# A Mamba skip term moved from VectorE to ScalarE and TensorE

**Profile.** One profiled execution on the slowest core, in us unless ns is written; L12 is line 12 of the kernel. 1 busy time (PEld: TensorE's weight loads), 2 busy tenths in 40 slices (PEclk: granted clock), 3 DMA queues, 4 the chain that ended last, 5 costly groups with the idle time before them and its releaser, 6 DMA issues.

```text
span 4650.4 us, 86685 instructions
## 1 busy us (share of the span) xinstructions
PE 4296.5 (92%) x22400; PEld 3631.6 (78%) x22400; DVE 4128.6 (89%) x5136; ACT 3493.5 (75%) x9388; POOL 3822.2 (82%) x3211
## 2 busy tenths in 40 slices
PE   7999999999999999999999999999999999999974
PEld 6878888787878878787887878788787878878753
DVE  6039999999999999999999989999999999999999
ACT  2058877777887777788777878878787887878785
POOL 1048889888888988888898888889888888888887
PEclk9899999999999999999999999999999999999976
DMA  6443343344333334433333444333344333334300
GB/s 237 156 157 127 122 132 119 115 150 140 125 119 132 119 119 150 138 127 119 129 119 122 150 131 131 122 119 123 129 150 129 129 122 122 125 129 150 98 1 5
DMA packets 311109, 585.93 MB, mean 126 GB/s; under 512 B 34736, under 2 KB 34992, under 8 KB 309968
## 3 DMA queue, kind: packets, MB, share of 16 engines
q1 hardware_dynamic: 310480, 578.99, 38.1%
HBM read 562.08 MB, written 16.78 MB: 124 GB/s over the span
## 4 chain that ended last, share of the span: by engine, by line
PE 41%; POOL 19%; issue 17%; DVE 14%; ACT 8%; DVEq 1%; DMA 0%; POOLq 0%; ACTq 0%; SPq 0%
POOL bx L459 14%; PE g L1074 13%; PE m L1175 9%; PE m L1202 9%; DVE hx L860 8%; PE y L1094 5%; DVE pr L869 3%; POOL pr L474 2%; ACT bc L738 2%; ACT hx L605 2%; PE m L1224 1%; PE m L1127 1%; POOL delta L495 1%; PE m L1119 1%; POOL bx L466 1%
## 5 line engine op out<-in xcount | busy, mean ns | idle before, releaser
L860 DVE TENSOR_TENSOR_SCAN hx<-hx,bx 128x512 f32<-128x512 f32 x2048 | 2494.8, 1218 | 184.2 <-ACT hx L605 171.4
L459 POOL TENSOR_TENSOR bx<-du,bc 128x1024 f32<-128x1024 f32 x1024 | 2435.3, 2378 | 81.5 <-DVE hx L860 65.0
L1074 PE MATMUL g<-adj_sb,sup_sb 128*128 128x256 f32 x8192 | 1972.3, 386 | 1.4 <-DVE x1n L849 1.1
L605 ACT ACTIVATE hx<-delta,a_neg 128x256 f32<-128x256 f32 x4096 | 1789.7, 469 | 66.2
L1074 PEld LDWEIGHTS g<-adj_sb,sup_sb 128*128 128x128 f32 x8192 | 1526.8, 194 | 211.7 <-issue 21.2
L869 DVE TENSOR_TENSOR pr<-hx,bc 128x512 f32<-128x512 f32 x2048 | 1378.1, 673 | 74.9 <-PE y L1094 74.9
L1094 PE MATMUL y<-ident,pr 128*128 128x128 f32 x5632 | 778.9, 282 | 128.0 <-POOL pr L474 74.5
L1094 PEld LDWEIGHTS y<-ident,pr 128*128 128x128 f32 x5632 | 682.0, 145 | 234.6 <-POOL pr L474 99.4
L474 POOL TENSOR_TENSOR pr<-pr 128x512 f32<-128x512 f32 x640 | 815.6, 1274 | 11.6 <-DVE pr L869 10.9
L601 ACT ACTIVATE state<-hx 128x2 f32<-128x2 f32 x2044 | 339.7, 166 | 580.6 <-DVE pr L869 559.4
L1175 PE MATMUL m<-uraw,taps 128*128 128x256 f32 x2048 | 466.9, 380 | 41.3 <-ACT u L647 41.3
(11 more groups left out here) (96 smaller groups left out, 3187.2 us busy)
## 6 DMA issues: line engine op xcount, KB each, us to landing
adj_sb<-adj_g SPq DMA_DIRECT2D x1024, 256.0 KB, 2.8
sup_sb<-support SPq DMA_DIRECT2D x1024, 256.0 KB, 3.3
delta<-x_tok SPq DMA_DIRECT2D x16, 512.0 KB, 3.8
support<-ysb SPq DMA_DIRECT2D x16, 512.0 KB, 2.9
xin<-x_fm SPq DMA_DIRECT2D x32, 256.0 KB, 2.6
out<-ob SPq DMA_DIRECT2D x32, 256.0 KB, 2.0
bc<-w_in_t SPq DMA_DIRECT2D x2, 2048.0 KB, 11.0
bx<-w_out SPq DMA_DIRECT2D x2, 1024.0 KB, 9.4
```

Source lines behind the costliest of these rows:

```text
L459: pool.tensor_tensor(bx[:, k:k + 2, :].rearrange("p s (a t) -> p (s a) t", a=2), v, bc[:, 0, np_:np_ + 2, :].rearrange("p s (a t) -> p (s ...
L605: ins = act.activation(hx_bank[i % HX_RING][:, a * T:(a + 1) * T], delta[:, d, :], ACT.Exp, scale=a_neg[:, n:n + 1])
L860: dve.tensor_tensor_scan(hx, hx, bx[:, i % BX_RING, :], 0.0, ALU.mult, ALU.add).then_inc(scan_done, 1)
L1074: ins = pe.matmul(g_bank[:, f * T:(f + 1) * T], sup_sb[:, r % RING, kt % KL * F + f * P:kt % KL * F + (f + 1) * P], adj_sb[:, r % RING, kt ...
```

**Old kernel.**

| | before |
|---|---|
| time, median of 3 | 4654.78 us |
| profiled execution, its own time | 4652.19 us |
| its span in the trace | 4650.4 us |
| granted TensorE clock, mean share of full speed | 0.968 |
| busy TensorE (PE) | 4296.5 us, 92% |
| busy VectorE (DVE) | 4128.6 us, 89% |
| busy GpSimd (POOL) | 3822.2 us, 82% |
| busy ScalarE (ACT) | 3493.5 us, 75% |

**Computes.**

```python
x = x + matmul(adj, matmul(layernorm(x), gnn_weight)) + gnn_bias
h = layernorm(x) @ W_fc1.T + b_fc1
u, z = split(h @ W_in.T)                     # 1024 channels each
u = silu(causal_conv4(u) + conv_b)
dt, B, C = split(u @ W_xproj.T)              # 32, 16, 16
delta = softplus(dt @ W_dt.T + b_dt)
for t in tokens:                             # 16 states for each channel
    state = exp(delta[t] * A) * state + (delta[t] * u[t]) * B[t]
    y[t] = sum over states of state * C[t]
y = y + u * D                                # the skip; D has one value per channel
y = y * silu(z)                              # the gate
x = x + (y @ W_out.T) @ W_fc2.T + b_fc2
```

**Patch.** ScalarE makes `ud = u * D`, one 128x256 tile for each `d`, at slot 5 of that tile's eight slots. TensorE transposes `ud` into `y_bank` with two more accumulating transposes ahead of the tile's last row sum. `add_skip` and its semaphore are gone from VectorE; `gate` stands where `add_skip` stood, one slot earlier than before, and waits for the turn back itself. `tensor_work` counts the two transposes as 0.5, and `vector_work` drops the weight of the skip, so that the graph matmuls are spread anew.

```diff
--- before.py
+++ after.py
@@ -68,6 +68,7 @@
 SUM_AT = (6, 6, 8, 8, 10, 10, 10, 10)
 HALVE_LAG = 5
 AT_YCOPY = 3
+AT_UD = 5
 AT_YBACK = (38, 39, 3, 5)
 AT_SKIP = (39, 40, 4, 7)
 AT_OUT = (7, 8, 9, 10)
@@ -135,7 +136,7 @@
 
 def tensor_work(i):
 
-    w = 0.5 * sum(2 - is_halved(j % SLOTS) for j in SUM_ROWS[i])
+    w = 0.5 * sum(2 - is_halved(j % SLOTS) + (j % PAIRS == PAIRS - 1) for j in SUM_ROWS[i])
     w += 4 * (i in AT_OUT) + (i in AT_YBACK)
     w += 2 * (i in (AT_MEAN, AT_VAR))
     w += 4 * (i in AT_U) + 8 * (i in AT_C) + 4 * (i in AT_Z)
@@ -147,7 +148,7 @@
 def vector_work(i):
 
     w = 4.0
-    w += 2.2 * (i in AT_SKIP) + 1.5 * (i - 1 in AT_SKIP) + 1.5 * (i == AT_STORE) + 2.2 * (i == AT_GREAD)
+    w += 1.5 * (i in AT_SKIP) + 1.5 * (i == AT_STORE) + 2.2 * (i == AT_GREAD)
     w += 1.5 * (i in (AT_MEAN + 1, AT_XN))
     w += 2.6 * (i in AT_FIX) + 1.9 * (i - 1 in AT_FIX)
     return w
@@ -206,6 +207,7 @@
         du = sb("du", [P, E, T])
         uraw = sb("uraw", [P, E, HIST + T])
         ysb = sb("ysb", [P, E, T])
+        ud = sb("ud", [P, 2, T])
         xd = sb("xd", [P, T])
         xr1, xr2 = xc[:, 0, :], xc[:, 1, :]
         xs = sb("xs", [P, T], BF16)
@@ -314,7 +316,7 @@
         sum_done = sem("sum_done")
         y_copied = sem("y_copied")
         y_back = sem("y_back")
-        y_skip = sem("y_skip")
+        ud_done = sem("ud_done")
         y_done = sem("y_done")
         o_mm = sem("o_mm")
         o_free = sem("o_free")
@@ -729,6 +731,12 @@
                     act.wait_ge(y_back, count(s, h, E // 2, d // 2 + 1 - E // 2))
                 act.activation(ysb[:, d, :], y_bank[:, 0:T], ACT.Copy).then_inc(y_copied, 1)
 
+            def scale_u(s, h, d):
+
+                if not (isinstance(s, int) and s == 0 and h == 0 and d < 2):
+                    act.wait_ge(sum_done, count(s, h, SLOTS, (d - 1) * PAIRS))
+                act.activation(ud[:, d % 2, :], u[:, h, d, :], ACT.Copy, scale=cols[:, C_D + d:C_D + d + 1]).then_inc(ud_done, 1)
+
             def read_bc(s, h, n):
 
                 np_, w = BC_ORDER[n]
@@ -748,6 +756,8 @@
                             copy_y(s, h, i // PAIRS - 1)
                         elif before:
                             copy_y(s - 1 + h, 1 - h, E - 1)
+                    if i % PAIRS == AT_UD:
+                        scale_u(s, h, i // PAIRS)
                     for g in range(1, E // 2):
                         if g > 1:
                             read_dt(s, h, g, i)
@@ -868,17 +878,9 @@
                     dve.wait_ge(sum_done, count(s, h, SLOTS, i - PR_RING + 1))
                 dve.tensor_tensor(pr[:, i % PR_RING, :], hx_bank[i % HX_RING][:, :], bc[:, 1, np_, :], ALU.mult).then_inc(pr_done, 1)
 
-            def add_skip(s, h, k):
+            def gate(s, h, k, following):
 
                 dve.wait_ge(y_back, count(s, h, E // 2, k + 1))
-                for a in range(2):
-                    d = 2 * k + a
-                    y = m_bank[Y_BANK[k]][:, a * T:(a + 1) * T]
-                    dve.scalar_tensor_tensor(y, u[:, h, d, :], cols[:, C_D + d:C_D + d + 1], y, ALU.mult, ALU.add).then_inc(y_skip, 1)
-
-            def gate(s, h, k, following):
-
-                dve.wait_ge(y_skip, count(s, h, E, 2 * k + 2))
                 dve.wait_ge(silu_done, count(s, h, 2, 2))
                 if k == 0:
                     dve.wait_ge(u_hist, count(s, h, 1, 1 + following))
@@ -932,9 +934,9 @@
                 for k in range(E // 2):
                     if i == AT_SKIP[k]:
                         if k < 2:
-                            add_skip(s, h, k)
+                            gate(s, h, k, following)
                         elif before:
-                            add_skip(s - 1 + h, 1 - h, k)
+                            gate(s - 1 + h, 1 - h, k, True)
 
             def second_step(s, h, i, before, following):
 
@@ -944,13 +946,6 @@
                             rectify(s, h, g)
                         elif following:
                             rectify(s + h, 1 - h, g)
-                for k in range(E // 2):
-                    if i == AT_SKIP[k]:
-                        if k < 2:
-                            gate(s, h, k, following)
-                        elif before:
-                            gate(s - 1 + h, 1 - h, k, True)
-
             def chunk(s, h, before=True, following=True):
                 for i in range(SLOTS):
 
@@ -986,7 +981,6 @@
             iteration(n_sup - 1, following=False)
             unit_mult(n_sup - 1, 1, SLOTS - 1)
             for k in (2, 3):
-                add_skip(n_sup - 1, 1, k)
                 gate(n_sup - 1, 1, k, False)
             finish(n_sup - 1, 1)
 
@@ -1089,6 +1083,11 @@
                 if np_ == 0 and not (first and d == 0):
                     pe.wait_ge(y_copied, count(s, h, E, d))
                 parts = 1 if is_halved(i) else 2
+                if np_ == PAIRS - 1:
+                    pe.wait_ge(ud_done, count(s, h, E, d + 1))
+                    for b in range(T // P):
+                        pe.matmul(y_bank[:, b * P:(b + 1) * P], ud[:, d % 2, b * P:(b + 1) * P], ident[:, :],
+                                  is_transpose=True, start=False, stop=False, skip_group_check=True)
                 for a in range(parts):
                     for b in range(T // P):
                         ins = pe.matmul(y_bank[:, b * P:(b + 1) * P], pr[:, i % PR_RING, a * T + b * P:a * T + (b + 1) * P],
```

**Outcome.** About level: a run takes 0.23% more time than it did.

The changed kernel takes 4660.94 us (median of 19 runs, 4657.54 to 4672.49), the kernel before 4650.29 us (median of 19 runs beside them): a ratio of 1.0023, 95% interval 1.0017 to 1.0029. The change makes the kernel slower by about 11 us.

What follows compares the result with a forecast made beforehand. The prediction took VectorE to set the pace in the chunk loop, with TensorE close behind at 92% busy. Its terms, -56 + 14 + 14 = -28 us, gave 4627 us, between 4570 and 4685 us.

Steps and rivals of the forecast that it cites:

- The gain, forecast as 56 us: VectorE, chunk loop: only the skip pairs at slots 4 and 7 count, 2 x 0.87 x 32 = 56 us won.
- The scalings, forecast as 14 us: ScalarE: one of eight scalings per chunk stands just ahead of the SiLU, lengthening that wait, 32 x 0.44 = 14 us.
- The transposes, forecast as 14 us: TensorE: 512 transposes, some 71 us, go mostly into about 354 us of idle time; 14 us become new waits.
- I take a fifth of it, 14 us, as new waits: TensorE: a fifth of the transposes' 71 us becomes waits, as row sums come in bursts and the tile's last sum lengthens.
- The sum: Whole kernel: -56 + 14 + 14 = -28 us, so about 4627 us.
- a late TensorE as the way to a slower kernel: Projection and convolution stages: TensorE is the limit, two thirds of 71 us show, about 4700 us; slower by over 0.2%: 0.29.

**Why the prediction was wrong.**

The main cause of the measured outcome: shedding the skip is worth 49 us, not VectorE's 111.4 us, and the work that replaces it costs 59 us, most of it TensorE's. With the skip left out and nothing in its place the kernel took 4602.22 us, 49 us less than before; with ScalarE's scalings alone 4618.38 us; with the transposes alone 4642.57 us; with both 4660.94 us.

- **The gain, forecast as 56 us: near in total, in part by luck.** The forecast held that the two pairs of skips at slots 39 and 40 stand ahead of a wait for ScalarE's SiLU run and are lost, and that only those at slots 4 and 7 count, with 0.87 us each. With the skip left out and nothing in its place, 49 us were measured. The wait ahead of slot 41 grew from 3.00 to 3.98 us in that run, by just the 0.97 us that VectorE came earlier, as forecast. The pairs at slots 4 and 7 gave 48 us there (a pair moves what follows by 0.78 us, not 0.87). Not forecast was that one gate moved ahead of the wait and won 0.59 us a chunk, 19 us in all, of which 11 us went again in longer waits for row sums around slot 35 and slower stretches between slots 18 and 34. These parts come to 56 us in the loop; about 4 of the 7 us between that and the 49 lie ahead of the first scan, where the change has no part. VectorE's two instructions that correct the softplus also became 31 us longer in that run; what they cost is not separated.
- **The scalings, forecast as 14 us: right.** They measured 16 us on their own, although ScalarE spends 126.2 us on them. About three quarters of that cost lies at slots 39 to 41, behind the one scaling per chunk that precedes the SiLU; the other seven cost little.
- **The transposes, forecast as 14 us: this is the step that failed.** "I take a fifth of it, 14 us, as new waits" took a fifth of 71 us, because TensorE was idle 354 us. They measured 40 us, more than half of the 71 us. (The 71 us were low, too: in the trace the transposes are busy 100.3 us, though TensorE's whole busy time rose by 40 us.) TensorE's idle time took up less than half of them. They come ahead of a tile's last row sum, and three things wait for TensorE behind them. Without any added work and then with the transposes alone, VectorE waits 1.43 and 1.83 us for row sums at slot 35, 0.10 and 0.45 us for the output at slot 12, and ScalarE's copy ahead of the SiLU waits 1.38 and 1.60 us, through which the delay reaches slot 41. The stages with these waits hold 2.09 of the 2.89 us that the transposes cost in two chunks. Most of the rest, 0.81 us, lies at the turn of the hardware loop, where TensorE stands idle longer and the turns scatter; whether it is the transposes' doing stays open.
- **The sum.** With 40 in place of 14 us, -56 + 14 + 40 gives -2 us; with the 49 and 16 us as measured it gives +7 us, and 11 us were measured. The forecast had named a late TensorE as the way to a slower kernel but priced it at 4700 us, with two thirds of the 71 us and no gain left. The delay was near that share; the gain at slots 4 and 7 stayed.
- **The new spread of the graph matmuls is not the cause.** With the old weights the changed kernel took 4667.17 us. The new ones put four more graph matmuls ahead of slot 35 and lengthen slots 34 to 38 (1.19 us above the kernel before in two chunks, against 0.73 us with the old ones), but slots 12 to 17 stand 0.75 us above it and not 2.51 us.

**What to carry to other kernels.**

When a loop has two engines near their limit, work taken from one of them is worth little where that engine next waits for something that doesn't come earlier: it only waits longer. Compare the stretch from one such wait to the next, not the engine's total. Idle time of the engine that receives the work counts only where that work stands in its program: here 512 transposes ahead of row sums that others wait for cost 40 us, more than half of the 71 us that they were thought to occupy, on an engine with 8% to spare. What an addition costs and what a relief is worth are best measured apart: one run with neither half of the new work, and one with each half alone.

**What was not expected of the hardware.**

- On the way into the next turn of the hardware loop, engines of this kernel stand still with nothing to wait for in the profile. TensorE's gap there was 5.1 to 6.0 us in each of 12 turns, all of it put down to issue, in the kernel in which tiles 0 to 3 kept their skip on VectorE. In the kernel before it was 2.7 to 3.3 us, put down to issue in 4 turns and to VectorE's multiply in 8. Both kernels with half of the change lost 2.1 and 2.4 us in two chunks there and came out 0.8 to 1.0% slower than the kernel before. Why these two and not the others was not tried; it stays open.
- VectorE's first correction of the softplus (two SBUF operands, 128x512) took from 0.67 to 2.28 us in the kernel before and up to 2.82 us in the changed one, its mean going from 1192 to 1259 ns, although nothing of it was changed. In the kernel before, all 53 of the 128 that took over 1 us began while a GpSimd instruction was running and ended 0.54 to 0.55 us after that one did; the 61 that began with none running took 0.67 to 0.69 us. So the trace shows VectorE's instruction held until GpSimd's is done; no run took GpSimd's away. The Trainium skill, SBUF — State Buffer, section SBUF: two separate sides, says that a VectorE operation with two SBUF inputs and a GpSimd operation that reads SBUF lock each other out of a shared port pair; the trace agrees with it.
